# Two lanes of one batch each, with a planned order on every engine, in a transformer decoder kernel

## Chip, cores and metric

The kernel runs on one core of one Trainium2 chip, as one launch. The metric is the device time in microseconds (us), the median of the runs. The core has five engines that run side by side, each of which takes its own instructions strictly in their order and meets the others through semaphores: TensorE (PE, with its weight loads as PEld), VectorE (DVE), ScalarE (ACT), GpSimd (POOL) and SyncE (SP, which only issues transfers here).

## The reference

Four sequences (batches) of 512 tokens by 128 features, float32, go through two decoder layers. Each sub-layer is `x = x + f(layernorm(x))`:

- a token mix with a decaying scan along the sequence (64 states);
- a block with self attention (16 heads of 32, 512 keys, softmax, a mask after it), an MLP of 512, then cross attention on 77 context tokens of 64 features, and a second MLP; both MLPs use the exact Gelu;
- a feed-forward of 512 with Relu and its hidden values rounded to fp8;
- a gated linear attention (16 heads of 8), computed here as a scan per pair of value channels;
- a second cross attention on the context (16 heads of 8);
- a mixture of 8 experts, two of which get a softmax weight for each token.

No batch needs anything of another one. What is shared is the weights, and some weights are prepared on the chip (transposes, roundings, spreads) before use.

## The kernel before

The four batches go in two passes of two (`PASSES = 2`, `BP = 2`, L22 to L24). Inside a pass all five engines walk through the same list of stages, and nearly every stage is a loop `for b in range(BP)`: first batch 0, then batch 1, then the next stage. Every engine has this list written out once, in blocks under `@block.tensor` (L309 on), `@block.sync`, `@block.scalar`, `@block.vector` and `@block.gpsimd`; the order of work on an engine is simply the order of that code. The stages of a pass, with the names that the prediction uses:

- **front**: context keys and values (L391, L392), input normalization, token mix, its scan, and the queries, keys and values of the self attention (L361, L424);
- **a1**, the self attention: 32 steps (2 batches of 4 groups of heads and 4 blocks of 128 queries). For each, PE makes the scores (`a1_scores`, L440), DVE the row maxima (L1180), ACT the exponentials and row sums (L853), DVE the inverses (L1184), POOL scales the probabilities (L1549), PE transposes them (`a1_turn`, L450), ACT and DVE bring those to SBUF (L863, L1194), and PE multiplies by the values (L464). The loop runs these at offsets of up to three steps, over a ring of three buffers for the probabilities (`P_RING`);
- **out and MLP** of a1: projection (`narrow_tm`, L373), a normalization, the hidden layer (`wide_fm`, L361, with the Gelu on ACT at L878) and its projection;
- **cross a2**, 16 units of 8 heads (PE L515, L524, L537; DVE L1233 to L1245; ACT L914, L911; POOL L1562), **out and MLP** of a2, and the **feed-forward**;
- **gla**, the linear attention (PE L589, L604; DVE scans L1327; POOL L1584; ACT a chain of Exp and Ln, L948 to L978), with its projection;
- **cross xa**, as a2, and **moe**, the experts (PE L361, L645, L661 with 8-row weights, L668, L670).

A normalization is always the same little chain: statistics on DVE (`stats`, L1075 to L1084), the inverse root on POOL (`ln`, L1485), four scalings on DVE (`norm`, L1089), four transposes on PE (`turn`, L352) and a copy with scale and bias on ACT (`to_fm`, L804 to L808). There are 12 of them per batch.

PSUM is cut for good into three pairs of banks and two single banks. `Banks.open` gives them out in turn, and the next fill of a pair or bank waits until its last reader has freed it.

Start and end of a pass: SP (42 us of issues) and ACT (40 us) first issue all loads of weights, the two queues' x and context last (L687, L688); then ACT, DVE, PE and POOL prepare weights, and every engine waits for all groups of loads before it begins the first pass. The second pass loads its x when the first has read its own, but DVE waits at L1104 until the results of the pass are stored (`x_free`).

Of the kernel before, what the change touches and what calls it, by code (L numbers as in the profile page):

```python
# [13 lines left out]
P = 128  # L21
# [20 lines left out]

class Tally:


    def __init__(self, nc, ctx, totals):
        self.nc, self.ctx, self.totals = nc, ctx, totals
        self.sems, self.made, self.seen = {}, {}, {}
        self.turn = 0
# [6 lines left out]
    def by(self, name, n=1):  # L56

        if self.turn == 0:
            self.made[name] = self.made.get(name, 0) + n
        return self.sem(name), n  # L60

    def at(self, eng, it, name, n):


        n = self.seen[eng.engine, name, it] = max(n, self.seen.get((eng.engine, name, it), 0))
        return self.sem(name), it * self.totals.get(name, 100) + n


class Banks:

    def __init__(self):
        self.uses = {}
        self.it = 0
        self.begin()

    def begin(self):
        self.fills, self.frees = {}, {}  # L80
        self.turn = {"pair": 0, "one": 0}

    def open(self, key, kind, slot, frees, told):
        if slot is None:
            slot = self.turn[kind] % {"pair": 3, "one": 2}[kind]
            self.turn[kind] += 1
        name = f"{kind}{slot}"
        self.fills[name] = self.fills.get(name, 0) + told
        before = self.frees.get(name, 0)
        self.frees[name] = before + frees  # L90
        assert (self.it, key) not in self.uses, key
        self.uses[self.it, key] = (name, self.fills[name], before, before + frees)
        return self.uses[self.it, key]

    def find(self, key):
        return self.uses[self.it, key]


def decoder(nc, a, out, totals):
    with ExitStack() as ctx:  # L100
        tally = Tally(nc, ctx, totals)
        banks = Banks()
# [7 lines left out]
        def slot(name):  # L110
            k = int(name[-1])
            return psum[:, 2 * k:2 * k + 2, :] if name.startswith("pair") else psum[:, 6 + k, :]
# [16 lines left out]
        decay_fm = sb("decay_fm", [S0, T])  # L129
# [43 lines left out]
        scratch = sb("scratch", [P, 5 * BP, T])  # L173
        work = [scratch[:, b, :].rearrange("p (i d) -> p i d", i=NT) for b in range(BP)]
        fm1 = [scratch[:, BP + b, :] for b in range(BP)]
        fm2 = [scratch[:, 2 * BP + b, :] for b in range(BP)]
        normed = [scratch[:, 3 * BP + b, :].rearrange("p (i d) -> p i d", i=NT) for b in range(BP)]
# [1445 lines left out]
```

## Time and profile before

| | us |
|---|---|
| median of 3 runs | 1256.44 |
| lowest, highest | 1255.46, 1257.6 |
| the profiled execution, its own time | 1253.97 |
| its span, first to last instruction | 1252.2 |

The profile is of that one execution. An engine's busy time counts overlapping instructions once; a matmul's length is modelled and has a tail in which the next one already runs, so a PE that is busy all the time still has some room. "Idle before" names what ended a wait. "Granted clock" (PEclk) is the share of TensorE's full clock in a stretch: 1.00 is 2.4 GHz, 0.50 is 1.2 GHz.

### The profile page before, as it was taken

Reading aid. Unit: us, or ns where it says so; the run is one execution under the profiler, and the core shown is the slowest. Engines: PE = TensorE matmul, PEld = TensorE weight load, DVE = VectorE, ACT = ScalarE, POOL = GpSimd, SP = SyncE. Lnnn points to the kernel's source line nnn. Section 1 sums busy time; section 2 is a strip of 40 time slices with the busy share of each in tenths; the row PEclk is TensorE's granted clock in tenths of the full one; section 3 lists DMA queues with packets and bytes.
Section 4 is the critical chain, followed back from the end, with each engine's and each line's share of the span. In section 5 each row is a group of like instructions: output and inputs, shape, how many; then the busy total and the mean of one; then the engine's idle time right before and its main releaser. Section 6 shows DMA issues by size and latency. Waiting matters only on the chain.

```text
span 1252.2 us, 15959 instructions
## 1 busy us (share of the span) xinstructions
PE 929.2 (74%) x6018; PEld 570.2 (46%) x6018; DVE 734.7 (59%) x1575; ACT 526.0 (42%) x1014; POOL 413.5 (33%) x387
## 2 busy tenths in 40 slices
PE   0355999995597678588868299998658786749978
PEld 0233455564375433366455145555436653325736
DVE  0466588864684466585224847887459626947631
ACT  0111588852363252354201148888216435115530
POOL 2203266543243114243011325556324310533310
PEclk9986899997798888799655589999779988859975
DMA  7400000000000000000010000000000000000000
GB/s 110 82 1 0 1 1 2 2 1 1 1 1 1 1 1 0 1 1 1 1 35 1 0 1 1 1 2 1 1 1 1 1 1 0 1 0 1 1 1 17
DMA packets 33510, 8.61 MB, mean 7 GB/s; under 512 B 23427, under 2 KB 33051, under 8 KB 33435
## 3 DMA queue, kind: packets, MB, share of 16 engines
q1 hardware_dynamic: 23680, 6.43, 2.6%
q10 hardware_dynamic: 9755, 1.17, 0.7%
q8 instruction: 48, 0.79, 0.2%
q14 instruction: 27, 0.22, 0.1%
HBM read 6.55 MB, written 1.05 MB: 6 GB/s over the span
## 4 chain that ended last, share of the span: by engine, by line
PE 52%; DVE 23%; ACT 13%; issue 8%; POOL 3%; DMA 0%; SPq 0%; DVEq 0%; POOLq 0%; ACTq 0%
PE psum L361 11%; PE psum L440 7%; PE psum L373 7%; DVE scratch L1089 6%; PE psum L450 4%; ACT scratch L863 3%; PE psum L515 3%; PE psum L464 3%; PE psum L670 3%; DVE stat L1075 2%; ACT room_p L853 2%; ACT room_p L911 2%; PE psum L661 2%; DVE room_p L1238 2%; PE psum L537 2%
## 5 line engine op out<-in xcount | busy, mean ns | idle before, releaser
L1549 POOL TENSOR_TENSOR room_p<-room_p,rrec 128x1024 f32<-128x1024 f32 (+3 forms) x128 | 158.3, 1253 | 160.4 <-DVE rrec L1184 160.4
L853 ACT ACTIVATE room_p<-psum,nmax 128x512 f32<-128x512 f32 x256 | 172.3, 691 | 16.0 <-DVE nmax L1180 15.9
L1180 DVE TENSOR_REDUCE nmax<-psum 128x2 f32<-128x1024 f32 x128 | 154.3, 1211 | 15.7 <-PE psum L440 13.3
L352 PE MATMUL psum<-ident,scratch 128*128 128x128 f32 x160 | 41.8, 415 | 145.9 <-DVE scratch L1089 145.3
L1485 POOL TENSOR_TENSOR rstd<-var_eps,minus_half 128x4 f32<-128x4 f32 x44 | 45.2, 1028 | 254.8 <-DVE var_eps L1084 254.8
L1562 POOL TENSOR_TENSOR room_p<-room_p,sm 128x616 f32<-128x616 f32 x64 | 77.6, 1215 | 146.3 <-DVE sm L1245 146.3
L440 PE MATMUL psum<-wide_k,wide_q 32*128 32x512 f32 x512 | 119.5, 659 | 5.9 <-ACT room_p L853 3.8
L352 PEld LDWEIGHTS psum<-ident,scratch 128*128 128x128 f32 x160 | 27.3, 207 | 159.5 <-DVE scratch L1089 156.3
L450 PE MATMUL psum<-ident,room_p 128*128 128x128 f32 x640 | 94.1, 288 | 7.5 <-ACT scratch L863 7.5
L450 PEld LDWEIGHTS psum<-ident,room_p 128*128 128x128 f32 x640 | 69.9, 144 | 64.4 <-issue 24.3
L1233 DVE TENSOR_REDUCE sm<-psum 128x8 f32<-128x616 f32 x64 | 50.5, 789 | 53.9 <-PE psum L515 51.3
L515 PE MATMUL psum<-wide_k,wide_q 128*128 128x308 f32 x256 | 81.1, 448 | 0.0
L524 PE MATMUL psum<-ident,room_p 128*77 128x128 f32 x512 | 69.2, 279 | 10.7 <-POOL room_p L1562 9.5
L914 ACT ACTIVATE room_p<-room_p 128x616 f32<-128x616 f32 x64 | 45.9, 717 | 68.1 <-DVE room_p L1238 68.1
L524 PEld LDWEIGHTS psum<-ident,room_p 128*77 128x77 f32 x512 | 60.7, 151 | 25.1 <-POOL room_p L1562 15.6
L863 ACT ACTIVATE scratch<-psum 128x512 f32<-128x512 f32 x96 | 54.1, 596 | 28.5 <-PE psum L450 28.4
L911 ACT ACTIVATE room_p<-psum 77x1024 f32<-77x1024 f32 x64 | 64.4, 1006 | 1.9 <-PE psum L524 1.5
L1584 POOL TENSOR_TENSOR wide_v<-wide_k,wide_q 128x512 f32<-128x512 f32 x32 | 40.2, 1277 | 74.3 <-DVE wide_k L1327 74.3
L806 ACT ACTIVATE scratch<-psum 128x512 f32<-128x512 f32 x20 | 11.9, 597 | 121.9 <-PE psum L352 121.9
L808 ACT ACTIVATE scratch<-psum,acol_a 128x512 f32<-128x512 f32 x16 | 12.4, 775 | 115.4 <-PE psum L352 115.4
L440 PEld LDWEIGHTS psum<-wide_k,wide_q 32*128 32x128 f32 x512 | 37.0, 186 | 50.1 <-ACT room_p L853 35.0
L1194 DVE TENSOR_TENSOR scratch<-psum,tri_gt 128x512 f32<-128x512 f32 x64 | 43.9, 686 | 22.6 <-PE psum L450 22.6
(258 smaller groups left out, 1794.2 us busy)
## 6 DMA issues: line engine op xcount, KB each, us to landing
li_a<-in_L_xattn_a_li_w_dram SPq DMA_DIRECT2D x4, 256.0 KB, 4.9
x_in<-in_x_dram SPq DMA_DIRECT2D x4, 256.0 KB, 3.5
out_dram<-x SPq DMA_DIRECT2D x4, 256.0 KB, 2.3
wide_k<-in_L_ffn_w_dram SPq DMA_DIRECT2D x2, 256.0 KB, 3.6
wq_a<-in_L_xattn_a_wq_dram SPq DMA_DIRECT2D x2, 256.0 KB, 7.8
wo_a<-in_L_xattn_a_li_w_dram SPq DMA_DIRECT2D x2, 256.0 KB, 5.5
moe_w<-in_L_ffn_w_dram ACTq DMA_DIRECT2D x2, 256.0 KB
gcol<-in_L_attn_dt_bias_dram ACTq DMA_DIRECT2D x16, 0.0 KB
```

What stands on the lines that cost most here:

```text
L361: m = mm(ps[:, n, :], w[0:k, (2 * j + n) * P:(2 * j + n + 1) * P], rhs, start=True, stop=True)
L373: m = mm(ps[:, i * P:(i + 1) * P], lhs(k, i), w(k), start=(k == 0), stop=(k == n_k - 1))
L440: mk = mm(ps[:, k, :], wide_q[b][r, m, tok(i)], wide_k[b][r, m, :], start=True, stop=True)
L450: m = pe.transpose(ps[:, tok(g)], p_ring[:, n % P_RING, g, tok(j)], ident[:, :])
L515: m = mm(ps[:, n, 0:HG * CK], wide_q[b][:, f, tok(i)], xk_wide[b][:, f].rearrange("p h t -> p (h t)"), start=True, stop=True)
L524: m = pe.transpose(ps[0:CK, n // 4, (n % 4) * P:(n % 4 + 1) * P], xp(u)[:, n, :], ident[:, :])
L853: ins = A(p_ring[:, n % P_RING, g, :], ps[:, k, :], ACT.Exp, bias=nmax[:, n % 2, g:g + 1], accum_out=rsum[:, n % 2, g:g + 1])
L863: A(pt_ring[n % 2][:, j, :, :], ps.rearrange("p (g s) -> p g s", g=HG), ACT.Copy).then_inc(*by(free))
L911: A(xpT(v), ps[0:CK].rearrange("p n (h s) -> p (n h) s", h=4), ACT.Copy).then_inc(*by(free))
L1180: V.tensor_reduce(nmax[:, n % 2, 2 * p:2 * p + 2], ps, AX_X, ALU.max, negate=True).then_inc(*by("row_max"))
L1549: G.tensor_tensor(part_p, part_p, last(rrec[:, n % 2, 2 * p:2 * p + 2], T - i * P), ALU.mult).then_inc(*by("p_scaled"))
L1562: G.tensor_tensor(xp(u), xp(u), last(sm[:, u % 4, 2, :], CK), ALU.mult).then_inc(*by("xprobs"))
```

## The change

The loop over two batches goes. Instead there are two lanes, `b = 0` and `b = 1`; each lane takes one batch through all stages and then its second batch (`PASSES = 2`), and nothing ties the lanes together but the engines, the PSUM banks, the shared ring of a1 and the prepared weights.

- `batch_parts` lists the parts of one batch (272 in the a1 loop alone, some 150 outside the loops of a1, the cross attentions and gla) with their engine, an assumed duration, what they come after, and the PSUM banks that they open.
- `schedule` plays this list for both lanes before the kernel is built: of all parts that could go next, the one with the earliest possible start is taken, and among equals the one that was ready first. The result is one fixed order of parts for each engine (`ORDER`) and a place in PSUM for every use (`SLOTS`), out of eight banks as four pairs or eight singles. `ALONE` lets only one lane at a time be inside a1 or inside the scans of gla. `LANE_OFFSET` is 0: both lanes may start at once.
- Each engine's program is a generator per lane that stops after every part; `run` lets the two go on in the planned order. On the chip this order is fixed: a part that is late holds up everything behind it on its engine, of either lane.
- Buffers: one ring of probabilities for a1 as before, for whichever lane is inside; the cross attentions, gla and the experts have buffers per lane. The first exponential of an a1 waits until the other lane's a1 before it has ended.
- Loads: x and context of lane 0 are the first issues of SP, then the weights of the token mix, then x of lane 1, then the rest in order of use (114 loads of weights on SP). ACT issues only the 11 loads of the context weights. Waits for loads stand where a weight is first used (`need`). Preparations for the feed-forward, gla and the experts move behind the first a1 of lane 0 as parts "prep". The next batch's x is loaded as soon as the last has been added up.
- Small moves: the context keys and values leave PSUM by ACT instead of DVE, with a bias added on POOL; the token mix's values leave PSUM by an additional ACT copy, and DVE's product reads SBUF; the four transposes of one weight leave in one ACT copy instead of four on DVE; a constant tile for the scan's decay (`decay_fm`) becomes a broadcast.

The core of the diff:

```diff
+A1_STEPS = NM * NT
+P_RING = 3
+LANE_OFFSET = 0.0
+X_UNITS = 2 * NT
+G_PAIRS = DS // 2
...
+def batch_parts(first):
...
+    def part(tag, eng, us, *after, opens=()):
+        rows.append((tag, eng, us, after, opens))
+        return tag, eng
...
+    at = chain("in_stats", None, ("dve", 3.0), ("pool", 2.2))
+    at = chain("in_norm", at, ("dve", 1.1), ("pe", 0.9, turned(LN_IN), ("one", "CT")), ("act", 1.3))
...
+    part(("a1", "gate"), "pe", 0.0, (("a1_q", 1), "act"), (("a1_k", 1), "dve"))
+    for n in range(A1_STEPS + 3):
+        t, v = n - 2, n - 3
+        if n < A1_STEPS:
+            for p in range(2):
+                part(("a1", "s", n, p), "pe", 0.55, (("a1", "gate"), "pe"), opens=[(("pair", "S", n, p), (("a1", "x", n, p), "act"))])
...
+                part(("a1", "m", n, p), "dve", 1.25, (("a1", "s", n, p), "pe"))
+                part(("a1", "x", n, p), "act", 1.35, (("a1", "m", n, p), "dve"))
...
+    at = halves("ffn_hid", at, 3.5, "act", 2.6, "hid_ffn")
...
+    at = chain("gla_log", at, ("act", 3.0), ("dve", 0.8))
...
+        part(("moe_mix", j), "pe", 1.75, at, opens=[(("pair", "gate_fm", j), (("moe_mix", j), "dve"))])
...
+    at = chain("moe_out", at, ("pe", 4.6, ("one", "moe")), ("dve", 0.7))
+    return rows
...
+HOP = 0.15
+ALONE = {("a1", "gate"): (("a1", "o", A1_STEPS - 1), "dve"), ("gla", "s", 0): (("gla", "g", G_PAIRS - 1), "pe")}
...
+def schedule(offset):
+    todo = {b: {e: [] for e in ENGINES} for b in range(BP)}
+    for b in range(BP):
+        for it in range(PASSES):
+            for tag, eng, us, after, opens in batch_parts((b, it) == (0, 0)):
+                opens = [(k, (b, it) + end) for k, end in opens]
+                todo[b][eng].append((it, tag, us, [(b, it) + a for a in after], opens))
+    at = {(b, e): 0 for b in range(BP) for e in ENGINES}
+    free = {e: 0.0 for e in ENGINES}
+    banks, done, order, inside = Banks(), {}, [], None
+    while True:
+        best = None
+        for b in range(BP):
+            for e in ENGINES:
+                if at[b, e] == len(todo[b][e]):
+                    continue
+                it, tag, us, after, opens = todo[b][e][at[b, e]]
+                if any(k not in done for k in after) or (tag in ALONE and inside not in (None, b)):
+                    continue
+                fit = banks.fit(opens, done)
+                if fit is None:
+                    continue
+                ready = max([done[k][1] + HOP for k in after] + [offset * b, fit[0] + HOP])
+                start = max(ready, free[e])
+                behind = ready
+                if best is None or (start, behind) < best[0:2]:
+                    best = (start, behind, b, e, fit[1])
+        if best is None:
+            break
+        start, _, b, e, names = best
+        it, tag, us, after, opens = todo[b][e][at[b, e]]
+        banks.take((b, it), opens, names)
+        if tag in ALONE:
+            inside = b
+        if (tag, e) in ALONE.values():
+            inside = None
+        free[e] = start + us
+        done[b, it, tag, e] = (start, start + us)
+        at[b, e] += 1
+        order.append((b, it, tag, e))
+    assert all(at[b, e] == len(todo[b][e]) for b, e in at), at
+    return order, banks.uses, done
...
+ORDER, SLOTS, TIMES = schedule(LANE_OFFSET)
+A1_ORDER = [(b, it) for b, it, tag, e in ORDER if tag == ("a1", "gate")]
...
+        def run(eng, lane):
+            lanes = [lane(b) for b in range(BP)]
+            for b, it, tag, e in ORDER:
+                if e == eng:
+                    got = next(lanes[b])
+                    assert got == tag, (got, tag)
...
+            batch_in(0, 0)
             load("w_mix", mixcol[:, 0:1], col(a["L0_attn_shift_gate"]))
...
+            for it in range(1, PASSES):
+                for b in range(BP):
+                    sp.wait_ge(*Side(b, it - 1).at("x_in_free", 1))
+                    batch_in(b, it)
+                for b in range(BP):
+                    batch_out(b, it - 1)
+            for b in range(BP):
+                batch_out(b, PASSES - 1)
+            for b in range(BP):
+                sp.wait_ge(*Side(b, PASSES - 1).at("stored", 16))
```

The order and the tags of all other parts follow the stages as above, with the same operations and shapes per batch as before.

## Rows read from the trace of the kernel before

**Rows 1.** The page: its span line and the busy time of each engine.
```profile
span 1252.2 us, 15959 instructions
...
PE 929.2 (74%) x6018; PEld 570.2 (46%) x6018; DVE 734.7 (59%) x1575; ACT 526.0 (42%) x1014; POOL 413.5 (33%) x387
```

**Rows 2.** Busy time by stage, first pass; columns: stretch, length, engines, clock, DMA.
```profile
core 0: us, PE busy (x) PEld busy (x) DVE busy (x) ACT busy (x) POOL busy (x), PEclk, DMA share, GB/s
0.00:55.60 55.60, 3.96 (x17) 2.65 (x17) 11.62 (x63) 2.64 (x9) 13.58 (x48) 1.00 0.63 108
55.60:137.00 81.40, 53.29 (x160) 30.24 (x160) 46.20 (x114) 15.01 (x20) 15.57 (x20) 0.79 0.00 0
137.00:274.40 137.40, 124.88 (x1215) 69.05 (x1208) 108.74 (x192) 113.75 (x304) 79.17 (x64) 0.98 0.01 1
274.40:333.60 59.20, 36.35 (x181) 25.05 (x178) 28.46 (x87) 12.53 (x16) 18.02 (x14) 0.77 0.00 0
333.60:383.20 49.60, 43.52 (x450) 31.81 (x448) 39.49 (x64) 31.91 (x41) 19.40 (x16) 1.00 0.01 1
383.20:434.00 50.80, 37.30 (x212) 26.47 (x212) 19.83 (x68) 14.74 (x22) 11.78 (x11) 0.87 0.00 1
434.00:509.00 75.00, 52.41 (x115) 23.16 (x116) 49.77 (x73) 26.70 (x33) 22.02 (x19) 0.82 0.00 0
509.00:533.60 24.60, 14.78 (x43) 8.19 (x42) 13.61 (x23) 7.40 (x12) 8.86 (x6) 0.72 0.00 1
533.60:578.60 45.00, 40.58 (x433) 29.95 (x433) 35.91 (x60) 28.44 (x38) 19.41 (x16) 0.96 0.00 1
578.60:645.30 66.70, 57.72 (x212) 38.78 (x208) 16.85 (x64) 10.94 (x17) 4.09 (x4) 0.67 0.02 4
645.30:657.30 12.00, 0.67 (x3) 0.42 (x3) 5.12 (x31) 0.73 (x3) 3.15 (x4) 0.50 0.24 69
```

**Rows 3.** Start of the kernel, instructions in time: start, length, engine, line.
```profile
22.64 2.67 ACTq L679 DMA_DIRECT2D wk_xa<-in_L_xattn_Wk_dram  x1
...
28.08 6.60 SPq L679 DMA_DIRECT2D wk_a<-in_L_xattn_a_wk_dram  x1
...
42.27 0.51 SPq L687 DMA_DIRECT2D x_in<-in_x_dram  x1
...
42.77 0.15 DVE L1010 TENSOR_SCALAR mixcol<-mixcol 128x1 f32<-128x1 f32 x1 [42.77 <-ACT gcol L776]
...
51.08 0.86 DVE L1075 BATCH_NORM_STATS2 stat<-x_in 128x6 f32<-128x128 f32 x4
```

**Rows 4.** The chain of waits, TensorE pieces: start, length, line.
```profile
126.08 6.87 PE psum L361 x16
...
274.49 7.36 PE psum L373 x64
...
293.51 8.98 PE psum L361 x16
...
609.02 13.95 PE psum L661 x16
623.39 2.00 PE psum L670 x8
```

**Rows 5.** ScalarE in time, the decay of the linear attention.
```profile
445.48 0.62 ACT L952 ACTIVATE wide_o<-wide_o 128x512 f32<-128x512 f32 x1
446.12 1.28 ACT L954 ACT_TABLE_LOAD   x1
447.41 0.63 ACT L954 ACTIVATE wide_o<-wide_o 128x512 f32<-128x512 f32 x1
```

**Rows 6.** Groups of instructions by line: ScalarE table loads, VectorE normalizations.
```profile
L1089 DVE TENSOR_SCALAR scratch<-scratch,mv,rstd 128x128 f32<-128x128 f32 x64 | 37.8, 651 | 0.8
...
L1089 DVE TENSOR_SCALAR scratch<-x,mv,rstd 128x128 f32<-128x128 f32 x80 | 33.8, 485 | 3.0 <-POOL rstd L1517 2.2
...
L878 ACT ACT_TABLE_LOAD x6 | 7.7, 1283 | 0.1
```

**Rows 7.** In time: normalizations of VectorE beside GpSimd's spread of the keys.
```profile
284.06 8.27 DVE L1089 TENSOR_SCALAR scratch<-scratch,mv,rstd 128x128 f32<-128x128 f32 x8
...
285.24 4.45 POOL L1530 TENSOR_TENSOR wide_k<-xk_a,head_rows 128x1232 f32<-128x1232 f32 x2
```

**Rows 8.** In time: a normalization with GpSimd idle.
```profile
588.24 1.11 DVE L1089 TENSOR_SCALAR scratch<-x,mv,rstd 128x128 f32<-128x128 f32 x4
```

More of the change, by code:

```diff
@@ new lines, in loads_once, with need, a1_before @@
+        def loads_once(eng):
+            seen = set()
+            def need(*groups):
+                for g in groups:
+                    if g not in seen:
+                        seen.add(g)
+                        eng.wait_ge(sem(g), 16 * N_LOADS[g])
+            return need
+        def a1_before(b, it):
+            n = A1_ORDER.index((b, it))
+            return Side(*A1_ORDER[n - 1]) if n else None
+        N_LOADS = {"w_mix": 12, "w_ctx": 11, "w_a1": 15, "w_a2": 13, "w_ffn": 4, "w_gla": 54, "w_xa": 10, "w_moe": 6}
@@ new lines, in lane @@
+                    for s in range(G_PAIRS + 3):
+                        if s < G_PAIRS:
+                            gla_spread(s)
+                            yield "gla", "s", s
+                        if s >= 3:
+                            gla_gather(s - 3)
+                            yield "gla", "g", s - 3
+                    pe.wait_ge(*at("o_squared", 1))
+                    ps, full = room("GM")
+                    mm(ps, head_blocks[:, :], qk_sq[b][:, 0, :], start=True, stop=True).then_inc(*full)
@@ L647, in _ @@
-                    wide_fm("hid_moe", b, moe_w1[:, :, :].rearrange("p e h -> p (e h)"), fm1[b])
-                for b in range(BP):
-                    pe.wait_ge(*at("gates", b + 1))
-                    pe.wait_ge(*room(("gatesT", b), "one"))
-                    ps, full = opened
+                    m.then_inc(*full)
+                    yield "moe_route"
+                    yield from wide_fm("moe_hid", "hid_moe", fl(moe_w1), fm1[b])
+                    pe.wait_ge(*at("gates", 1))
+                    ps, full = room("gatesT")
@@ L667, in _ @@
+                    ps, full = room("moe")
                     for i in range(NT):
@@ L999, in _ @@
+                    act.wait_ge(*filled("gatesT"))
+                    ps, free = held("gatesT")
+                    A(gatesT[b], ps[0:NX, :], ACT.Copy).then_inc(*free)
+                    yield "moe_gates_fm"
+            run("act", lane)
         @block.vector
@@ L1598, in decoder @@
+            run("pool", lane)
+        assert cnt == N_LOADS, cnt
         return tally.made
```

2133 lines of the change are left out of this document (1147 added, 986 removed).

## The prediction

> **What bounds the kernel now.** I read the page's busy times first, then the stages, then the chain of waits. The page says that no engine is full: PE 929.2 us of 1252.2, DVE 734.7, ACT 526.0, POOL 413.5 [rows 1]. The table by stage tells why [rows 2] (the second pass repeats it). There are two kinds of stage. In a1 and the two crosses a deep loop keeps several engines busy at once: in a1 PE 124.88 of 137.40 us (91%), ACT 83%, DVE 79%; in cross a2 PE 43.52 of 49.60 (88%), in cross xa 40.58 of 45.00 (90%). These take 232 us of a pass. In the other stages, some 358 us of a pass, the two batches walk down a chain of normalizations, products and activations, and PE is busy for only 61% (36.35 of 59.20, out and MLP of a1) to 73% (37.30 of 50.80), until the experts (57.72 of 66.70, at a granted clock of 0.67). Two stretches hold hardly any work of PE: 55.60 us before the first stage, 12.00 us between the passes. So the bound is the chain of one stage after another; the two batches are always in the same stage and fight for the same engine.
>
> **The change, step by step.** The sum is made against the profiled execution, 1253.97 us (span 1252.2 and 1.77 around it), 2.5 us under the median of the runs.
>
> *Start.* DVE's first statistics of x begin at 51.08 us, since ACT issues loads until 41 us and DVE's preparation waits for ACT's first Exps (42.77); x itself is issued at 42.27 [rows 3]. After the change SP issues x first, and ACT only 11 loads. By the rows these cost 2.67 (one strided weight), 6.60 (the other big one; on SP today) and some 5 us for the nine others, from 3 us on: ACT is free at 17, its four Exps end at 19, and with a shorter preparation DVE is at its statistics at about 23 us. Gain 28 us (bounds 15, if two queues at once slow the 6.60, and 33). The other 114 loads stay on SP, at about 0.5 us each until 65 us; the first a1 needs its weights only at 90 us, gla's later still. So they cost nothing; if that cover failed, the first MLP would wait.
>
> *Between passes.* The 12.00 us go, since the next x arrives early and a lane waits only for its own result.
>
> *The middle.* Lanes can be in different stages, so that the 39% in which PE waits in one lane's chain are open to the other. I cost this as capacity. PE's busy time after the start is 929.2 - 4.0 = 925.2 us. Part of it is the low clock: eight expert products took 2.00 us, where 64 of the same size took 7.36 (0.92 for eight), sixteen times over, 17 us; sixteen products of 512 columns took 13.95 us with 8-row weights where sixteen took 6.87 elsewhere, twice, 14 us; twelve other such groups lie between 6.87 and 9.47 (8.98 is shown), about 1.1 above on average, 13 us [rows 4]. With the other lane's work in between I let all 44 us come back; the bounds are 0 (PE was already busy throughout the experts and yet slow) and 62 with the smaller pieces. That leaves 881 us. The best share of PE that any stage reaches with in-order engines is 0.88 to 0.91; I take 0.90 for the whole middle: 979 us. DVE, at its best share of 0.80 (39.49 of 49.60), would need 723/0.80 = 904, so PE stays the first bound.
>
> *Edges.* The lanes start together (offset 0), so the front goes as today: 81.40 us in which PE does 53.29; at 0.90 that would be 59, so 22 us are lost. Then only one may enter a1, and the other has nothing to do: that sets the lanes apart by one a1 of one batch, 68.7 us, and at the end the later lane is alone for as long, with PE at 0.61 instead of 0.90: another 22 us.
>
> *ScalarE's tables.* The change mixes the two lanes' functions on ACT. An Exp after another function had a load of 1.28 us before it (446.12), and the next instruction followed 1.29 us after its start [rows 5]. Today there are 25 of these in nine groups, the largest with six at 1283 ns [rows 6], because both batches share one switch. A lane by itself needs two for each of three Gelu stages and five in gla and the experts, 44 in all, and where the other lane is in an Exp loop (232 of 590 us) the two halves of a Gelu stage are likely cut apart: about 11 more. So 30 more loads, 38 us of ACT; ACT has room, so a third of it on the path, 13 us (bounds 0 and all). The planner's prices hardly hold them (2.6 to 3.2 us for two halves of four activations). The Trainium skill speaks against the change here: by "ScalarE: Activation LUTs", section "Table sets: the hidden batching unit", activations should be batched by set, and by "What ACT_TABLE_LOAD costs" a drain more than doubles the price, to about 2.66 us; that would make the term 27 us. These rows show no such drain: the load starts as the instruction before ends.
>
> *DVE beside POOL.* The four scalings of a normalization take 1.11 us with POOL idle [rows 8], but eight took 8.27 us while POOL spread keys for 4.45 us and went on with sums [rows 7]. Over the kernel the groups lie at 485 and 651 ns apiece against 278 [rows 6], so 192 of them lose some 40 us already. With two lanes POOL is busy in more of them, though its busy share is only 33%: I add 5 us to the path (bounds -20 and +25). The Trainium skill's "SBUF — State Buffer", section "SBUF: two separate sides", gives the rule: a port pair that VectorE and GpSimd share is locked for a whole instruction, the loser waits. The rows agree.
>
> *Small moves.* The context copies leave DVE for ACT and POOL, about 10 us each way in all, beside other work. The extra ACT copy in the token mix, 0.6 us four times, lies under the 3.3 us reciprocal of the other lane. The preparations behind the first a1 (POOL 6.5 us planned) lie beside the second lane's a1. All zero; uncovered they would cost 10 us.
>
> *Sum.* 28 (start) + 979 + 22 + 22 + 13 + 5 = 1069 us of span, 1071 with what lies around, 1074 beside the median. Most of the gain, 28 + 12 apart, is idle time of PE in the chains.
>
> **Rivals.**
> - *Better overlap.* Matmul time has tails that other work can fill; at 0.95 of PE and 62 us back, (925 - 62)/0.95 + 28 for the start + 30 for the edges = 966 us. For: weight loads are busy for only 46% [rows 1]. Against: no stage today is above 0.91. The Trainium skill's "Perfetto Trace Analysis", section "Identifying the Most-Contended Engine", says that PE's matmul busy time measures its room badly and weight loads better; the 46% agrees with it.
> - *ACT slows the a1 loop.* All 24 Gelu halves and 16 of gla's switches fall between the other lane's Exps: 64 loads or 82 us on the path instead of 13, and up to 25 of port waits: 1143 to 1168 us. For: ACT is at 83% in a1. Against: a1 is less than a quarter of the time.
> - *The lanes stay in step*, so that the change does not do what it says: first come, first served lets equal lanes alternate everywhere but in a1. Only start and gap are gained: 1256 - 28 - 12 = 1216 us. Against it: a1's lock.
> - *Coupled queues, slower.* The order is fixed by assumed prices. Each engine holds parts of both lanes in line, so a late part stops the other lane too, and banks change hands in the planned order. The planner takes 4.6 us for the expert products of a batch and 3.5 for spreading the gates; the rows have 11 (eight groups of 2.00 and what lies between) and 7.0 (half of 13.95) [rows 4], at a clock that it does not know. The gain of 182 us is gone when the some 600 chain parts outside the loops are late by 0.30 us on average: about the length of a hop. At 0.35 us the time is 1284 us.
>
> **How the numbers follow.** A measurement of this kernel can tell about 0.2% from no change. My forecast, 1000 to 1140 us: 0.52. Better overlap: 0.13. ACT: 0.15. In step: 0.08. Slower: 0.10. No change: 0.02, where coupling just eats the gain. So faster 0.88, same 0.02, slower 0.10. The range reaches from the better overlap (965) past the ACT rival to 1200; it leaves out the slower case, no change, most of the lock step, and a tail below.
>
> **What would show it.** Right: first statistics at 20 to 30 us; no gap at the middle; PE busy 0.85 to 0.92 in slices between 10% and 90% of the span, its total down to 870 to 910 us at a clock of over 0.9; 50 to 70 table loads; a1 of one lane at 75 to 100 us instead of 68.7, with the other lane's products in it. Wrong: PE's share in the middle stays under 0.8 and its waits are for parts of the other lane (coupling), or ACT is over 90% busy in a1 with loads between Exps, or both lanes show the same line side by side outside a1.

## The result, and the profile after

The changed kernel takes 1235.8 us (median of 4 runs, 1234.8 to 1236.5) beside 1257.0 us of the kernel before on the same chip: a ratio of 0.983 (0.982 to 0.985). I had forecast 1074 and a range of 965 to 1200. The profiled execution took 1236.3 us.

The page of the changed kernel: span, busy times, and two rows of 40 slices (tenths of TensorE's busy time, and of its granted clock).

```profile
span 1234.6 us, 16065 instructions
PE 941.3 (76%) x6018; PEld 582.7 (47%) x6018; DVE 731.2 (59%) x1548; ACT 561.8 (46%) x1067; POOL 419.0 (34%) x389
...
PE   2769888797767888677998896687899937657477
...
PEclk9678988898887999787998966778898777778786
```

TensorE does the same 6018 products in 941.3 us, not 929.2 [rows 1]; nothing of the low clock came back. The slices show no hole in the middle, but a worse last fifth. Next are the busy times by stretch. I cut them where lane 0 or lane 1 enters or leaves a1, from its first score product (L692) to the last copy of its results (L1434); lane 0 leaves the kernel at 964 us.

```profile
core 0: us, PE busy (x) PEld busy (x) DVE busy (x) ACT busy (x) POOL busy (x), PEclk, DMA share, GB/s
0.00:19.00 19.00, 1.20 (x4) 0.60 (x4) 2.09 (x8) 1.87 (x5) 7.24 (x31) 1.00 0.57 82
...
94.00:168.00 74.00, 66.21 (x622) 36.90 (x618) 56.48 (x99) 57.43 (x154) 39.88 (x32) 0.95 0.00 1
168.00:315.00 147.00, 123.01 (x1018) 79.93 (x1010) 99.37 (x207) 91.64 (x197) 66.90 (x62) 0.88 0.00 1
...
560.00:639.00 79.00, 67.38 (x625) 39.05 (x624) 59.80 (x111) 59.71 (x157) 44.35 (x35) 0.91 0.00 1
...
843.00:983.00 140.00, 120.31 (x959) 76.31 (x952) 89.50 (x176) 86.20 (x192) 55.95 (x45) 0.87 0.01 3
...
19.00:964.00 945.00, 762.54 (x5014) 471.37 (x5018) 612.88 (x1297) 477.97 (x940) 350.23 (x308) 0.85 0.03 7
964.00:1234.00 270.00, 177.53 (x1008) 110.77 (x997) 116.23 (x245) 81.96 (x122) 61.53 (x50) 0.78 0.01 3
```

- The start is 19 us instead of 51 [rows 3].
- Lane 0's a1 takes 74 and 79 us. Lane 1's takes 147 and 140 us, twice as long, and TensorE is not idle in it: 123.01 of 147 us.
- With two lanes TensorE is busy for 762.54 of 945 us (0.81). Then lane 1 is alone for 270 us, at 0.66 and a clock of 0.78.
- The doubled a1 is not all that sets lane 1 back. Its first a1 ends 148 us behind lane 0's, its first result leaves 261 us behind: the stages after that a1 take it 429 us, where lane 0 took 315. The two results leave here (start, length, transfer):

```profile
483.45 0.41 SPq L1020 DMA_DIRECT2D out_dram<-x  x1
744.51 0.41 SPq L1020 DMA_DIRECT2D out_dram<-x  x1
```

What fills lane 1's a1 is in the chain of waits (columns: start, length, engine, tile, line, count).

```profile
178.33 5.04 PE psum L640 x32
183.38 0.45 PE psum L700 x4
...
183.85 1.57 ACT scratch L1138 x3
185.43 1.35 ACT room_p L1129 x4
...
186.96 1.12 DVE nmax L1412
188.08 0.09 DVE scratch L1339
...
188.25 4.52 DVE scratch L1339 x3
...
192.82 0.66 PE psum L620 x4
193.47 1.06 PE psum L692 x4
194.53 5.33 PE psum L628 x8
199.86 1.06 PE psum L692 x4
200.92 1.02 PE psum L700 x8
201.94 3.59 PE psum L640 x32
```

The lines of a1 (L692 scores, L1412 maxima, L1129 Exp, L700 transposes, L1138 evacuations) belong to lane 1. In between stand lane 0's output product (L640, 5.04 us), its normalization (L1339, 4.52 us for three scalings), its first MLP product (L628, 5.33 us, two halves back to back) and its second (L640, 3.59 us). Each is one part in the planned order, the first MLP product two in a row, and everything of lane 1 that is queued behind it waits. The two chains run one after the other here.

The plan has this too. `schedule` of the changed kernel, played without the chip, ends at 1131 us; in it lane 1's a1 takes 139 and 127 us beside 72 and 73 of lane 0, and lane 1 is alone for 243 us. So it takes no late part to double the loop: the rule doubles it at its own prices.

### The profile page after: what moved, and what is told of

It is laid out like the page before. It is cut to its first block, busy times and chain, and to the rows that moved or that the text cites. A ratio compares the mean times of both kernels' runs of the same rounds, so it can differ in the third digit from the quotient of the medians.

```text
span 1234.6 us, 16065 instructions
## 1 busy us (share of the span) xinstructions
PE 941.3 (76%) x6018; PEld 582.7 (47%) x6018; DVE 731.2 (59%) x1548; ACT 561.8 (46%) x1067; POOL 419.0 (34%) x389
## 4 chain that ended last, share of the span: by engine, by line
PE 53%; DVE 26%; ACT 11%; issue 6%; POOL 3%; ACTq 1%; DVEq 0%; POOLq 0%
PE psum L628 10%; PE psum L640 8%; DVE scratch L1339 7%; PE psum L692 5%; PE psum L700 5%; PE psum L778 4%; PE psum L771 3%; ACT room_p L1129 3%; DVE nmax L1412 3%; PE psum L795 3%; DVE stat L1325 2%; PE psum L934 2%; PE psum L620 2%; DVE scratch L1483 2%; DVE sm L1478 2%
## 5 line engine op out<-in xcount | busy, mean ns | idle before, releaser
L1129 ACT ACTIVATE room_p<-psum,nmax 128x512 f32<-128x512 f32 x256 | 172.7, 694 | 49.0 <-DVE nmax L1412 48.7
L1412 DVE TENSOR_REDUCE nmax<-psum 128x2 f32<-128x1024 f32 x128 | 154.1, 1210 | 41.7 <-PE psum L692 41.3
L692 PE MATMUL psum<-wide_k,wide_q 32*128 32x512 f32 x512 | 115.5, 672 | 34.4 <-ACT room_p L1129 26.9
L620 PE MATMUL psum<-ident,scratch 128*128 128x128 f32 x160 | 38.0, 381 | 127.9 <-DVE scratch L1339 124.3
L1729 POOL TENSOR_TENSOR scratch<-scratch,sm 128x616 f32<-128x616 f32 x64 | 77.6, 1217 | 138.9 <-DVE sm L1489 138.9
L700 PEld LDWEIGHTS psum<-ident,room_p 128*128 128x128 f32 x640 | 80.5, 156 | 47.1 <-issue 28.7
L700 PE MATMUL psum<-ident,room_p 128*128 128x128 f32 x640 | 97.3, 303 | 2.6 <-POOL room_p L1770 2.4
L1208 ACT ACTIVATE scratch<-scratch 128x616 f32<-128x616 f32 x64 | 45.9, 717 | 82.9 <-DVE scratch L1483 82.9
L778 PE MATMUL psum<-ident,scratch 128*77 128x128 f32 x512 | 72.6, 288 | 10.9 <-POOL scratch L1729 6.1
L778 PEld LDWEIGHTS psum<-ident,scratch 128*77 128x77 f32 x512 | 62.0, 156 | 31.1 <-POOL scratch L1729 15.1
L1204 ACT ACTIVATE wide_v<-psum 77x1024 f32<-77x1024 f32 x64 | 64.7, 1011 | 18.9 <-PE psum L778 18.3
L692 PEld LDWEIGHTS psum<-wide_k,wide_q 32*128 32x128 f32 x512 | 35.2, 191 | 78.1 <-ACT room_p L1129 50.7
L771 PEld LDWEIGHTS psum<-wide_k,wide_q 128*128 128x128 f32 x256 | 48.1, 201 | 31.8 <-issue 12.0
L1070 ACT ACTIVATE scratch<-psum 128x512 f32<-128x512 f32 x20 | 12.0, 598 | 110.7 <-PE psum L620 110.7
L1129 ACT ACTIVATION_READ_ACCUMULATOR room_p<-psum,nmax 128x1 f32 x256 | 54.5, 213 | 0.0
L1483 DVE TENSOR_TENSOR scratch<-psum,sm 128x616 f32<-128x616 f32 x64 | 51.2, 800 | 2.2
```

Source lines behind the costliest of these rows:

```text
L620: m = pe.transpose(ps[:, tok(i)], normed[b][:, i, :], ident[:, :])
L692: mk = mm(ps[:, k, :], wide_q[b][r, m, tok(i)], wide_k[b][r, m, :], start=True, stop=True)
L700: m = pe.transpose(ps[:, tok(g)], p_ring[:, n % P_RING, g, tok(j)], ident[:, :])
L771: m = mm(ps[:, n, 0:HG * CK], wide_q[b][:, f, tok(i)], xk_wide[b][:, f].rearrange("p h t -> p (h t)"), start=True, stop=True)
L778: m = pe.transpose(ps[0:CK, n // 4, (n % 4) * P:(n % 4 + 1) * P], xp(b, u)[:, n, :], ident[:, :])
L1129: ins = A(p_ring[:, n % P_RING, g, :], ps[:, k, :], ACT.Exp, bias=nmax[b][:, n % 2, g:g + 1], accum_out=rsum[b][:, n % 2, g:g + 1])
```

## The experiments

Theory 1: the order costs the time. The queues are planned first come, first served, and a long product of one lane then stops the loop of the other. Rivals: two chains overlap no further in whatever order (2); the low TensorE clock (3); ScalarE's table loads (3b); VectorE and GpSimd stopping each other (5). All ratios are to the kernel before, on the same chip. The last three columns are of the profiled execution: the four a1 in us (lane 0 and 1 with their first batch, then with their second; to about 1 us), the time from lane 0's last result to lane 1's, and ScalarE's table loads. The runs with one batch at a time, with Relu and of the kernel before stand in the text alone.

| run | us | ratio (95%) | a1: lane 0, 1; 0, 1 | lane 1 alone | table loads |
|---|---|---|---|---|---|
| the change | 1235.8 | 0.983 (0.982 to 0.985) | 74, 147; 79, 140 | 268 | 43 |
| short parts first | 1114.2 | 0.888 (0.886 to 0.889) | 72, 71; 77, 73 | 54 | 33 |
| measured prices | 1161.1 | 0.925 (0.923 to 0.926) | 79, 141; 82, 84 | 157 | 36 |
| both | 1115.2 | 0.888 (0.884 to 0.891) | 70, 73; 76, 69 | 26 | 36 |
| long products away from loops | 1116.7 | 0.890 (0.888 to 0.892) | 71, 81; 80, 74 | 40 | 34 |
| 128 rows | 1203.7 | 0.959 (0.957 to 0.960) | 74, 148; 79, 131 | 259 | 43 |
| GpSimd waits | 1175.6 | 0.935 (0.934 to 0.937) | 74, 146; 87, 133 | 253 | 41 |
| the last two | 1163.6 | 0.927 (0.926 to 0.929) | 74, 143; 88, 127 | 245 | 41 |
| all repairs | 1041.5 | 0.829 (0.828 to 0.831) | 70, 78; 73, 70 | 18 | 32 |
| all, rule searched | 1001.3 | 0.798 (0.797 to 0.800) | 70, 71; 71, 74 | 18 | 32 |

### The order: short parts first

```diff
+SHORT_FIRST = 0.4
...
-                if best is None or (start, behind) < best[0:2]:
-                    best = (start, behind, b, e, fit[1])
+                rank = start + SHORT_FIRST * us
+                if best is None or (rank, behind) < best[0:2]:
+                    best = (rank, behind, b, e, fit[1], start)
```

> The same parts, prices and banks; only the planner's rule changes: a part's start counts 0.4 of its own length later, so that of two parts that could start next the short one goes first (one dependency of GLA's ring is added to the plan, it was kept by chance before). Theory 1 (the order is what costs: a planned first-come-first-served queue lets the other lane's long products of 3.6 to 5.3 us stop the a1 loop, 140 to 148 us instead of 75, lane 1 falls behind and is alone for 268 us): the planner's own time falls from 1131 to 1038 us, so 1130 to 1160 us on the chip, a1 of lane 1 under 100 us, the lone tail under 120 us. Theory 2 (two chains of dependent parts overlap no further, in whatever order): 1225 to 1245 us, PE's share with two lanes still about 0.81. Theory 3 (the low TensorE clock): at most 30 us less.

Measured: 1114.2 us, 122 us less, and below what theory 1 said. All four a1 take 71 to 77 us, the lone tail is 54 us. Theory 2 falls. This order moved lane 1's first results ahead of the turning of the raw weights that lie in the same room, so what it computes is wrong and only its time counts; the runs "both" and "long products away from loops" have a dependency against that and nearly the same time.

### Prices alone

```diff
+MEASURED = {
...
+ 'pe': {'a1.s': 1.5,
...
+        'moe_out': 2.31,
...
-        rows.append((tag, eng, us, after, opens))
+        rows.append((tag, eng, us * MEASURED[eng].get(name, 1.0), after, opens))
```

> The same rule (first come, first served); only the planner's prices change, to the durations that the trace of the changed kernel shows (a batch's PE parts add up to 241 us instead of 180, the expert products 10.6 instead of 4.6, a normalization beside GpSimd 5.1 instead of 0.9). If wrong prices make the order bad: the planner's own time for this order is 1192 us, where the old order replayed at the same prices comes to 1252: some 60 us less, 1175 to 1195 us. If the rule of the order is bad and not its prices: 1225 to 1245 us, a1 of lane 1 still over 130 us. Theory 2 (the chains overlap no further): 1225 to 1245 us as well, with shorter lone tail and lower PE share before it.

Measured: 1161.1 us, 75 less, somewhat more than expected. The table shows where: lane 1's second a1 went from 140 to 84 us, the first stayed at 141. So with other prices another loop is cut to pieces; the rule still allows it.

### Both

```diff
+SHORT_FIRST = 0.3
...
+                if (b, it, tag) == (1, 0, ("a1", "gate")):
+                    after.append((0, 0, "prep_w", "act"))
```

> Both edits of the plan together: measured prices (as in the run with measured prices) and a rule that counts 0.3 of a part's length to its start, and one more dependency that the short-first order needs: lane 1 enters a1 only when the raw weights that stand in its room have been turned (in the first short-first run lane 1's results wrote over them, so its time stands for the order alone). The planner's own time is 1146 us against 1192 with measured prices alone, which took 1161, and 1038 at the old prices, which took 1114. Theory 1 (order): the two errors add up: 1085 to 1110 us, PE's share above 0.8 until the end, the lone tail 30 to 60 us. If both edits repair the same thing (keeping the other lane's long products out of a1): 1110 to 1125 us. Theory 2 (the chains overlap no further) has already fallen with the first short-first run.

Measured: 1115.2 us, inside the second case, and no better than the rule alone. Prices and rule repair the same thing.

### Only the long products, only beside a loop

Last of the runs, and the narrowest form of theory 1.

```diff
+AWAY = 1.0
...
+                rank = start + (AWAY if e == "pe" and us > 1.5 and inside not in (None, b) else 0.0)
```

> The changed kernel with its own prices and first come, first served, but for one kind of part: while one lane is inside a1 or GLA's loop, TensorE parts of the other lane with a planned price over 1.5 us count 1.0 us later (and lane 1 enters a1 only when the raw weights in its room have been turned). It tells whether the short-first order won by keeping just these long products out of the loop. The planner's own time is 1046 us, near the 1038 of short-first. Theory 1 in its narrow form (the long products in a1 are the whole of the order's cost): 1115 to 1135 us, a1 of every batch 70 to 85 us, the lone tail under 60 us. If the short-first order won elsewhere (in the chains, or by banks): 1170 to 1220 us.

Measured: 1116.7 us. Counting one kind of part one microsecond later is worth 119 us, nearly the 122 of the whole short-first order. The two dependencies that this run adds to the plan (a1's raw weights, and the one of GLA's ring) are not what helps: the planner with them alone, played without the chip, ends at 1135 us instead of 1131. The busy times of this kernel (columns as above), with both lanes and with lane 1 alone:

```profile
19.00:1070.00 1051.00, 870.13 (x5894) 540.69 (x5898) 705.13 (x1508) 539.04 (x1044) 410.18 (x356) 0.89 0.03 6
1070.00:1112.00 42.00, 30.47 (x128) 21.62 (x120) 8.70 (x33) 5.70 (x9) 2.01 (x2) 0.66 0.04 13
```

TensorE's share with two lanes is 0.83 instead of 0.81, hardly more. What changed is that this stretch now holds 870 of its 902 us, where the change left 178 us for a lane alone. The 119 us are not the order's alone: nine table loads (12 us) and 39 us of TensorE's busy time went with it, at a mean clock of 0.88 for 0.84.

### One batch at a time

```diff
+                rank = (it * BP + b, start)
```

> The planner always takes the earlier batch first, so a later batch gets an engine only where that does not delay the order of the earlier one in the queue: nearly one batch after another. Every theory: the plan says 1421 us; a lone batch takes 385 to 400 us by the tail of the changed kernel (249 us from the end of its a1), so 1480 to 1560 us. The number wanted is the lone batch from start to end and PE's share in it (0.61 to 0.66 expected), the unit in which the overlap of two lanes is counted. Under 1400 us a lone batch would not be bound by its chain, and theory 1 would have no lone tail to win back.

Measured: 1533.1 us. The second batch of this kernel, from its first statistics to its last result:

```profile
401.00:777.00 376.00, 251.69 (x1501) 150.89 (x1501) 182.04 (x384) 139.15 (x264) 101.82 (x87) 0.78 0.01 2
```

A lone batch takes 376 us at a TensorE share of 0.67, a little less time and more share than expected. Four make 1504 us. The kernel before does them in 1256, the change in 1236, the order repaired in 1117.

### The clock in the experts

```diff
-        expert_rows = sb("expert_rows", [NX, NM, P])
+        expert_rows = sb("expert_rows", [P, NM, P])
...
-        moe_b2 = sb("moe_b2", [NX, D])
+        moe_b2 = sb("moe_b2", [P, D])
...
+        gatesT_all = [scratch[b][:, 4, :] for b in range(BP)]
...
-                            m = mm(ps[:, n, :], expert_rows[:, 2 * j + n, :], gatesT[b], start=True, stop=True)
+                            m = mm(ps[:, n, :], expert_rows[:, 2 * j + n, :], gatesT_all[b], start=True, stop=True)
```

> The products with 8 rows (spreading of the gates, the bias of the experts) get 128 rows, 120 of them zero; count and columns of the products are the same. Theory 3, in the form of my prediction (the low clock in the experts comes from these products, 2.00 us for eight where 0.92 is possible, and is worth time): granted clock in the experts from 0.5 to over 0.9, moe products of 2.00 us down to about 1.0, PE busy 20 to 30 us less, 15 to 30 us less in all, since the last batch is alone there: 1206 to 1221 us. If the low clock comes from idle PE before it: nothing changes, 1230 to 1240 us. Theories 1 and 2: no more than what the last batch's experts alone give, about 10 us.

Measured: 1203.7 us, 32 less, 2 us past the upper end. TensorE in time, in the experts of lane 1's first batch, first the changed kernel and then this one (columns: start, length, line, tiles, count):

```profile
721.50 1.98 PE L926 MATMUL psum<-scratch,expert_rows 8*128 8x512 f32 x4
723.41 0.87 PE L795 MATMUL psum<-wide_v,xv_a 77*32 77x128 f32 x16
724.22 3.78 PE L926 MATMUL psum<-scratch,expert_rows 8*128 8x512 f32 x4
727.92 1.99 PE L778 MATMUL psum<-ident,scratch 128*77 128x128 f32 x8
...
733.50 2.08 PE L934 MATMUL psum<-moe_w,wide_q 128*128 128x128 f32 x8
```

```profile
719.56 1.88 PE L927 MATMUL psum<-scratch,expert_rows 128*128 128x512 f32 x4
721.37 0.65 PE L796 MATMUL psum<-wide_v,xv_a 77*32 77x128 f32 x16
721.95 1.98 PE L927 MATMUL psum<-scratch,expert_rows 128*128 128x512 f32 x4
723.77 1.04 PE L779 MATMUL psum<-ident,scratch 128*77 128x128 f32 x8
...
726.47 1.06 PE L935 MATMUL psum<-moe_w,wide_q 128*128 128x128 f32 x8
```

TensorE has no gap in either. With 8 rows the clock falls in the middle of the pair (1.98, then 3.78 us), though products of the other lane (L795) stand between the two, and the products behind it take twice as long, the other lane's transposes too (1.99 against 1.04). With 128 rows none does. The granted clock says the same, here over the experts of the changed kernel from that point on, and over those of this one with 10 us ahead of them:

```profile
724.00:748.00 24.00, 23.29 (x124) 17.15 (x117) 4.53 (x15) 3.24 (x4) 1.71 (x3) 0.50 0.05 12
```

```profile
709.00:732.00 23.00, 21.11 (x211) 15.67 (x209) 10.85 (x18) 11.66 (x17) 4.82 (x4) 0.93 0.00 1
```

So the first stretch runs at the lower of the two levels (1.2 of 2.4 GHz) with TensorE busy for 97% of it. The Trainium skill's "TensorE: Matmul & The Clock Gate", section "What's actually happening", says that the gate follows how busy TensorE has been. By that the first stretch should run at full clock; the rows show the lower level there, and the measurement decides.

### ScalarE's table loads

```diff
-                                ins = A(wide_q[b][:, m, :], ps[:, n, :], ACT.Gelu, bias=c[:, first + m:first + m + 1])
+                                ins = A(wide_q[b][:, m, :], ps[:, n, :], ACT.Relu, bias=c[:, first + m:first + m + 1])
```

> The changed kernel with Relu in place of Gelu in the two MLPs and the experts (so those values are others): same instructions and order, but the 14 table loads ahead of Gelu go, and with them most of the loads by which Exp comes back, some 22 to 26 of the 43. Theory 3b (table loads are on the path): each is 1.28 us, 28 to 33 us of ScalarE; if a third of it is on the path, as I predicted, 10 us less, if all, 30: 1205 to 1226 us. If ScalarE's room hides them: 1232 to 1239 us.

Measured: 1201.6 us (ratio 0.957, 0.955 to 0.958). ScalarE's table loads of the changed kernel that are gone here (L1174 is Gelu, L1208 and L1129 the Exps that come back):

```profile
L1174 ACT ACT_TABLE_LOAD x14 | 18.0, 1283 | 0.2
L1208 ACT ACT_TABLE_LOAD x5 | 6.4, 1283 | 0.1
...
L1129 ACT ACT_TABLE_LOAD x3 | 3.8, 1283 | 0.1
```

Four more of these kinds go as well; 17 are left of 43, all but one in the linear attention. 26 loads of 1283 ns are 33.4 us, and 34 us went, as much as their whole length, though ScalarE is busy for only 46% of the span. TensorE's busy time fell too, from 941.3 to 915.5 us (mean clock 0.86 for 0.84); how much of the 34 us is that and not the loads themselves stays open. With a price of 2.66 us (with the drain of the Trainium skill's "ScalarE: Activation LUTs", section "What ACT_TABLE_LOAD costs") these loads would be 69 us, an estimate by its figure; the run shows half.

### VectorE beside GpSimd

```diff
+                    def after_norm(n):
+                        pool.wait_ge(*at("normed", n + 1))
...
+                    after_norm(LN_A1H)
                     y_sum("a1", False)
...
-        part(t + "_y", "pool", 2.2 if t == "a1" else 3.4, (t + "_out", "dve"))
+        part(t + "_y", "pool", 2.2 if t == "a1" else 3.4, (t + "_h_norm", "dve"))
```

(four more groups in the same way)

> The changed kernel with GpSimd's sums and key spreading of a lane held back until VectorE has done the four scalings of that lane's normalization (one wait ahead of five groups; the plan gets the same dependencies; no price changes). Theory 5 (VectorE and GpSimd stop each other): the scalings take 5.1, 4.2 and 4.0 us beside GpSimd and 1.11 without, two more take 2.05: in all about 12 us less in the chain of each of four batches, 48 us of chains; two lanes overlap at 1236 us for 1505 us of lone chains, so 25 to 45 us less: 1190 to 1210 us. If the normalizations are covered by the other lane: 1225 to 1240 us; and if the sums held back become late themselves: 1240 to 1260 us.

Measured: 1175.6 us, 60 less, more than the theory's 25 to 45. Groups by line of the changed kernel (busy, mean ns of one, idle before), then of this one:

```profile
L1339 DVE TENSOR_SCALAR scratch<-scratch,mv,rstd 128x128 f32<-128x128 f32 x64 | 47.3, 800 | 6.1 <-POOL rstd L1698 5.7
L1339 DVE TENSOR_SCALAR scratch<-x,mv,rstd 128x128 f32<-128x128 f32 x80 | 33.9, 487 | 9.2 <-POOL rstd L1698 9.0 <-POOL rstd L1757 0.2
L620 PE MATMUL psum<-ident,scratch 128*128 128x128 f32 x160 | 38.0, 381 | 127.9 <-DVE scratch L1339 124.3 <-ACT room_p L1129 3.2
```

```profile
L1339 DVE TENSOR_SCALAR scratch<-scratch,mv,rstd 128x128 f32<-128x128 f32 x64 | 22.8, 419 | 6.1 <-POOL rstd L1698 5.6
L1339 DVE TENSOR_SCALAR scratch<-x,mv,rstd 128x128 f32<-128x128 f32 x80 | 24.1, 364 | 8.2 <-POOL rstd L1698 7.9 <-POOL rstd L1760 0.2
L620 PE MATMUL psum<-ident,scratch 128*128 128x128 f32 x160 | 37.2, 375 | 91.1 <-DVE scratch L1339 90.6
```

The 64 scalings that take 800 ns beside GpSimd (651 before, [rows 6]) take 419, TensorE's wait for them falls from 124.3 to 90.6 us, and VectorE does its 1548 instructions in 692.2 us instead of 731.2. That makes some 40 us. The rest is not settled. TensorE's busy time fell too, from 941.3 to 920.1 us. The plan has other dependencies and so another order, but at its own prices that order is no better (1138 us, played without the chip, for 1131), and a1 of lane 1 is nearly as long (146 and 133 us).

How the two engines stop each other shows in time in the changed kernel, in the four scalings of the chain above:

```profile
188.00 4.77 DVE L1339 TENSOR_SCALAR scratch<-scratch,mv,rstd 128x128 f32<-128x128 f32 x4
188.15 1.33 POOL L1721 TENSOR_TENSOR y_plus<-y_plus,rows 128x512 f32<-128x512 f32 x1
189.43 2.25 POOL L1712 TENSOR_TENSOR wide_k<-xk_a,head_rows 128x1232 f32<-128x1232 f32 x1
191.64 1.04 POOL L1770 TENSOR_TENSOR room_p<-room_p,rrec 128x512 f32<-128x512 f32 x1
```

The last three scalings end at 189.56, 191.76 and 192.76 us, each (by the trace) within 0.1 us of the end of one GpSimd instruction (189.48, 191.68, 192.68). The Trainium skill's "SBUF — State Buffer", section "SBUF: two separate sides", has the rule that a pair of ports is locked for whole instructions; these rows agree. The third GpSimd instruction is not of lane 0 but the scaling of lane 1's probabilities, which this run does not hold back.

### Do the repairs of cost add up, and is it the lanes?

The changed kernel, then the kernel before, each with these two edits (128 rows, GpSimd waits; in the kernel before GpSimd waits for both batches).

> The changed kernel with its own prices and its own first-come-first-served rule; only the two repairs that leave the order alone: GpSimd waits for the scalings (60 us by itself), the 8-row products get 128 rows (32 us by itself). If they touch different stretches they add up: 1236 - 60 - 32 = 1144 us, 1138 to 1155. If the experts' clock and the normalizations win the same waits, 1155 to 1175. Either way it stays over the 1041 us of the kernel with all repairs by the order's part, about 100 us, if theory 1 (order) holds beside the other causes; if the order mattered only because of late normalizations, it would come under 1100.

> The kernel before, with the same two repairs: GpSimd's sums, key spreading and added rows wait for the scalings of both batches, and the 8-row products get 128 rows. It tells what of the 195 us between the changed kernel and the one with all repairs has nothing to do with lanes. The normalizations lose some 40 us over the kernel before (192 scalings at 651 and 485 ns instead of 278), mostly on the path since both batches are in the same stage; the 8-row products some 17 + 14 us: 1256 - 71 = 1185 us at best, 1185 to 1215 expected. If the other batch covers the normalizations there: 1220 to 1230.

Measured: 1163.6 and 1175.0 us (the latter a ratio of 0.936, 0.935 to 0.938, and 10 us under its expected range). The edits are worth 72 us in the one kernel (92 if they had added up; so in part they win the same waits) and 80 in the other. So this gain does not need the lanes. With the two edits in both kernels the change is 11 us faster than the kernel before, as it was 21 without them, and lane 1 is alone for 245 us still.

### All repairs, and a searched rule

The first takes both edits of the plan and both cost repairs, with prices measured anew (the normalization in front of the first MLP, which GpSimd no longer slows, is priced at 1.24 times the first guess, at 5.65 in "measured prices"), and lets the plan see table loads:

```diff
+                sets = TABLE.get(group(tag), "") if e == "act" else ""
+                us += TABLE_LOAD * sum(p != q for p, q in zip(table + sets, sets))
                 start = max(ready, free[e])
```

> All repairs together: the plan gets measured prices, short parts first (0.3), and a price of 1.28 us for each table load that an activation would cause, so that it sees them; GpSimd waits for the scalings of a normalization; the 8-row products get 128 rows. The planner's own time is 1064 us, where a plan of the order alone, replayed with the table loads, comes to 1080 to 1095. If the causes are separate (order 120 us, GpSimd beside VectorE 60, table loads up to 34, clock in the experts 32): some of each is lost as the chains overlap better, so 1035 to 1070 us, PE's share 0.82 to 0.86, table loads under 40. If the repairs win the same waits (with PE at 0.80 the other lane covers a late normalization or a load): 1075 to 1110 us, and 0.80 of PE is the limit of two lanes in fixed queues. My prediction's 0.90 of PE in the middle would be 870 / 0.90 + 28 + 44 = 1039 us.

The second changes only the rank of the first:

```diff
-                rank = start + SHORT_FIRST * us
+                rank = start + SHORT_FIRST[e] * us + EARLIER.get((kind(tag), e), 0.0) + -0.6 * (inside == b)
```

> All repairs, and the planner's rule tuned by a search over what it would itself plan: a share of its length per engine (PE 0.19, ScalarE 0.74, VectorE 0.09, GpSimd 1.58), an earlier or later place for fourteen kinds of parts, 0.6 us earlier for the lane inside a1 or GLA. The planner's own time is 1021 us against 1064 for the kernel with all repairs, which took 1041.5. If the plan carries over: 1000 to 1015 us. If two lanes in fixed queues stop at the 0.82 of PE that was reached (or the order is tuned to the prices' errors): 1035 to 1050 us.

Measured: 1041.5 and 1001.3 us, the second at the lower end of its expectation, 20% below the kernel before. The page and the stretch with two lanes of the second:

```profile
span 999.1 us, 16081 instructions
...
PE 833.2 (83%) x6018; PEld 516.4 (52%) x6018; DVE 690.4 (69%) x1548; ACT 542.3 (54%) x1056; POOL 422.3 (42%) x392
...
PE   0668899988799888789985888998879988878996
...
PEclk9958999999999999999996899989999999999999
```

```profile
22.00:978.00 956.00, 818.49 (x5946) 507.14 (x5946) 682.56 (x1523) 534.14 (x1042) 413.20 (x358) 0.95 0.03 6
```

TensorE's share with two lanes is 0.86 (0.84 in the first), and no slice but the start is under 0.5. With measured prices the planner's own times (1064 and 1021 us) lie 2% above the chip's; with the original ones 1131 stood for 1236 us.

## Why the prediction was wrong

The span is 1234.6 us where the sum had 1069. In the sum's own terms, at its share of 0.90, three terms were too small. TensorE's busy time after the start was 940 us for 881: 66 us. The stretch with two lanes lost 98 us (945 - 762.5 / 0.90), where the sum had 40 (22 for the front, 13 for tables, 5 for GpSimd): 58 us. The lone tail lost 73 us (270 - 177.5 / 0.90) for 22: 51 us. The start gave back 9. With the long products away from the loops the same three come to 22, 44 and -14 us over the sum. So of the 122 us between these two spans 65 lie in the tail, 44 in TensorE's busy time, and only 13 in the share with two lanes.

- **Right: start and gap.** First statistics at 19 us, forecast 23, so 32 us gained for 28 (bound 33). The gap between the passes is gone.
- **Failed: the edges, "sets the lanes apart by one a1 of one batch, 68.7 us".** I costed the lone tail at 22 us. The order is fixed, and a product of 5 us stands in front of a loop whose parts take about one; so lane 1's a1 took 147 and 140 us against 74 and 79, the lanes were 148 us apart behind their first a1, 261 at their first results and 344 behind their second a1, and lane 1 was alone for 268 us at 0.66 of TensorE. Keeping the long products out of the loops left a tail of 40 us. The plan showed this before any run, and the forecast makes no use of it.
- **Failed: "I let all 44 us come back".** None did: 941.3 us busy, 12 more than before. I had let the other lane's work in between bring the clock back. In the experts it hangs on the products with 8 rows, with the other lane's work in between or not, and adding zero rows brought 30 us of TensorE's busy time and 32 of the total. Elsewhere the clock was higher in kernels that overlap more: the same 6018 products took 1012 us one batch at a time (clock 0.80), 941 in the change (0.84), 902 with long products away (0.88); with 128 rows as well, 851 with all repairs (0.93) and 833 after the search (0.95). My 881 lies between these.
- **Failed: "I take 0.90 for the whole middle".** I took the best share of a loop as what any mixture of two lanes would reach. The share was 0.81, 0.83 with the order repaired, 0.84 with all repairs and 0.86 after a search; no run here reached 0.90. What holds it there when the order is repaired is not shown.
- **Mis-sized: table loads.** 18 more, not 30; but a third on the path was too little. Taking 26 of them out brought their whole length; at that rate the 18 are 23 us for my 13.
- **Mis-sized: VectorE beside GpSimd.** The term was +5; VectorE's total hardly moved (731.2 for 734.7). I read the contention rightly in the rows, and costed only its change. Holding GpSimd back was worth 60 us here; in the kernel before it was run only together with the 128 rows (80 us).
- **The rival that came nearest** was "coupled queues": planner's prices that are too low, late parts that stop the other lane. It had 0.10 and a price by an average lateness of 0.35 us. Prices do count (75 us by themselves), but the plan doubles lane 1's a1 at its own prices: the runs show a few long parts at wrong places, with 119 to 122 us, so the kernel came out between that rival's 1284 and my 1074. That coupling would eat nearly all of the gain, as it did (21 us are left of 182), had 0.02 as "no change". "The lanes stay in step" gave 1216 us, near the measurement for the wrong reason: the lanes do part, and too far.

## What to carry to other kernels

When two streams share in-order engines under a fixed order, play the plan and read it before you forecast: this one showed the doubled loops and 243 us of a lane alone. Look for the longest part of one stream that lands inside the tight loop of the other: a rule that holds just those parts back by a microsecond was worth 119 of 1236 us. Price a plan from a trace of the kernel that it makes, table loads and stalls between engines included, and cost an overlap by where the streams are when they meet and by how long the last one is alone, not by the best share that one loop reaches. Before moving work, take what costs in any order: here 72 and 80 us lay in the two kernels, in GpSimd's work beside VectorE's scalings and in products with 8 rows.

## What the runs showed of the hardware that I had not expected

- Products with 8 rows bring TensorE's clock to its lower level while the engine is busy without a gap (clock 0.50, 23.29 of 24 us), and slow every product behind them, of either lane; the same products with 128 rows, 120 of them zero, keep it at 0.93.
- Without 26 of ScalarE's table loads (33.4 us) the kernel was 34 us faster, though ScalarE is idle for more than half of the time; 26 us of TensorE's busy time went with them.
- Four scalings of VectorE that alone take 1.11 us [rows 8] took 4.77 beside GpSimd, three of them each until the end of one GpSimd instruction; one wait ahead of five groups of GpSimd's work was worth 60 us.
